# A four-layer graph network: counting by two small one-hots, keys ahead in the running maximum, and one product per tile in the first message stage

### What does this kernel compute?

```python
# x: 12500 nodes x 128; src, dst: 200000 edges, sorted by dst; blocks of 128 nodes
def layer0(H, src, dst, W, b):
    agg = segment_max(H[dst], src)                    # 0 where a node has no edge
    return concat([H, agg], 1) @ W.T + b
def layer1(x, src, dst, edge_features):               # edge_features: 200000 x 50
    h = silu(concat([x[src], x[dst], edge_features], 1) @ msg_W1 + msg_b1)      # 256 wide
    agg = segment_sum(h @ msg_W2 + msg_b2, dst)
    u = silu(concat([x, agg], 1) @ upd_W1 + upd_b1)
    return x + u @ upd_W2 + upd_b2
x = layernorm(x + layer0(x, ...)); x = layernorm(x + layer1(x, ...))
x = layernorm(x + layer2(x, ...)); x = layernorm(x + layer3(x, ...))
```

### What does the change do?

In count, eight tiles are compared at once, all on VectorE, with the tile number innermost in memory; the destination's block number is split into 13 x 8, and one product of the two small one-hots counts the pairs for eight tiles, whose diagonal is summed at the end. In max, the product that spreads the keys goes one step ahead of the transposes of the rows. In edge1, a tile's sum is one product of 256 columns with nodes on the partitions; the product with the edge features takes 64 rows for each tile of the pair and writes to a bank of its own; ScalarE makes the index copy and the second one-hot's copy; VectorE loads sixteen block numbers at once. In node1, the sums are transposed, evicted over themselves by ScalarE, and then multiplied as before.

```diff
 count (K = 8, NH = 13, NL = 8):
-            for k in range(2):
-                last = pool.tensor_scalar(ohd[b][:, 2 + k, :], S.iota_b[:, 0:HI], hi[b][:, k:k + 1], None, ALU.is_equal)
-    (ScalarE: act.activation of hi, dist, ohd, four per step)
+    v.tensor_copy(wide[:], S.iota_b[:].rearrange("p (n k) -> p n k", k=1).to_broadcast([P, P, K]))
-    for out, w, key in ((ohls, P, S.lo_b), (ohhs, HI, S.hi_b)):
-        last = v.tensor_tensor(out[b][:], S.iota_b[:, 0:w].rearrange("p (k n) -> p k n", k=1).to_broadcast([P, G, w]),
-                               over(key[:, 0, bass.ds(g * G, G)], G, w), ALU.is_equal)
+    for out, w, key in ((ohls, P, S.lo_b[:, 0, t]), (ohhs, HI, S.hi_b[:, 0, t]),
+                        (ohdh, NH, dst_b[:, 0, t]), (ohdl, NL, dst_b[:, 1, t])):
+        last = v.tensor_tensor(out[b][:], wide[:, 0:w, :],
+                               key.rearrange("p (a k) -> p a k", a=1).to_broadcast([P, w, K]), ALU.is_equal)
...
-    pe.matmul(psD[b % 2][:, 0:G * HI], ones_b[:], ohd[b][:].rearrange("p k h -> p (k h)"), start=False,
+    pe.matmul(psD[0][0:NH * K, 0:NL * K], ohdh[b][:].rearrange("p h k -> p (h k)"),
+              ohdl[b][:].rearrange("p l k -> p (l k)"), start=False,
...
 max:
+                    wait(pe, s_down[o], n)
+                    for k in range(W):
+                        last = pe.matmul(ps_k[b % 2][:, k:W * P:W], mark[b][:, k:k + 1].to_broadcast([P, P]), S.ident_b[:],
+                                         start=True, stop=True)
+                    last.then_inc(s_k[b], 1)
+                elif s == 1:
...
-            runs(GT, [0, 1], NB, pe, step)
+            runs(GT, [0, 1, 2], NB, pe, step)
...
 edge1:
+        psH = [ph.ctx.enter_context(nc.psum_tensor(f"edge1_psH{k}", [P, G2, 2 * H], F32)) for k in range(2)]
...
+                    act.activation(ix[b][:], S.e_src[:, bass.ds(g * G2, G2)], ACT.Copy).then_inc(s_ix[b], 1)
...
-                    one_hot(v, oh[b % NB][:], S, S.e_dl, g)
+                    act.activation(oh[b % NB][:], ohb[b % 2][:], ACT.Copy).then_inc(s_hot[b], 1)
...
-                        last = pe.matmul(psH[b % 2][:, c], eT[b % 2][:], we[:, k, :], start=False, stop=True)
+                    for k in range(G2):
+                        c = slice(EP * k, EP * (k + 1))
+                        last = pe.matmul(psH[b % 2][:, k, 0:H], eT[b % 2][c, :], we[c, k, :], start=False, stop=True)
...
-                        for q in range(2):
-                            c = k * H + q * D
-                            last = pe.matmul(psA[b % 2][:, c:c + D], h[b % 2][:, k, q * D:(q + 1) * D],
-                                             oh[b % NB][:, k, :], start=True, stop=True)
+                        last = pe.matmul(psA[b % 2][:, k * H:(k + 1) * H], oh[b % NB][:, k, :], h[b % 2][:, k, :],
+                                         start=True, stop=True)
...
 node1:
+                    for k in range(n):
+                        last = pe.transpose(psT[q % 2][:, k * P:(k + 1) * P], agg[:, b0 + k, c * D:(c + 1) * D], S.ident[:])
...
+                    act.activation(agg[:, b0:b0 + n, c * D:(c + 1) * D],
+                                   psT[q % 2][:, 0:n * P].rearrange("p (k e) -> p k e", k=n), ACT.Copy).then_inc(s_Tc, 1)
```

More of the change, by code:

```diff
@@ L134, in count_phase @@
     with Phase(nc, "count") as ph:
-        G = 4
+        G, K, NH, NL = 4, 8, 13, 8
         zb = ph.sb("zb", [P, G * HI], BF16)
@@ L142, in count_phase @@
         f1 = ph.sb("f1", [P, TE])
-        hi_d = ph.sb("hi_d", [P, TE])
+        wide = ph.sb("wide", [P, P, K], BF16)
+        dst_b = ph.sb("dst_b", [P, 2, TE], BF16)
         ti = ph.sbs("ti", 2, [P, TE], I32)
[L145 to L149, removed]
+        ohls = ph.sbs("ohls", NB, [P, P, K], BF16)
+        ohhs = ph.sbs("ohhs", NB, [P, HI, K], BF16)
+        ohdh = ph.sbs("ohdh", NB, [P, NH, K], BF16)
+        ohdl = ph.sbs("ohdl", NB, [P, NL, K], BF16)
+        pairs = ph.sb("pairs", [P, NL, K])
+        spread = ph.sb("spread", [P, K, NH, NL])
         cnt = ph.sb("cnt", [P, G, HI])
@@ L271, in _ @@
             v.wait_ge(s_load, 144)
-            n = 11
+            v.wait_ge(s_key, 11)
+            v.tensor_copy(wide[:], S.iota_b[:].rearrange("p (n k) -> p n k", k=1).to_broadcast([P, P, K])).then_inc(s_key, 1)
+            n = 12
             for q, t in enumerate((S.src_key, dst_key)):
@@ L281, in _ @@
                 v.wait_ge(s_key, n)
-            v.tensor_copy(hi_d[:], S.hi_b[:, 1, :]).then_inc(s_key, 1)
+            v.tensor_scalar(ti[0][:], ti[1][:], 3, None, ALU.logical_shift_right).then_inc(s_key, 1)
+            v.wait_ge(s_key, n + 1)
+            v.tensor_scalar(ti[1][:], ti[1][:], NL - 1, None, ALU.bitwise_and).then_inc(s_key, 1)
             v.tensor_scalar(f0[:], types[:], 0.0, None, ALU.is_equal).then_inc(s_key, 1)
-            v.wait_ge(s_key, n + 2)
+            v.wait_ge(s_key, n + 3)
+            for q in range(2):
+                v.tensor_copy(dst_b[:, q, :], ti[q][:]).then_inc(s_key, 1)
             v.scalar_tensor_tensor(f1[:], S.lo_b[:, 1, :], 1.0, f0[:], ALU.add, ALU.mult).then_inc(s_key, 1)
-            v.wait_ge(s_key, n + 3)
+            v.wait_ge(s_key, n + 6)
             v.tensor_scalar(S.dst_lo0[:], f1[:], -1.0, None, ALU.add)
@@ L294, in step @@
                 last.then_inc(s_oh[b], 1)
-            runs(TE // G, [0], NB, v, step)
+            runs(TE // K, [0], NB, v, step)
             v.wait_ge(s_hist, 1)
             v.tensor_copy(cnt[:], psS[:, 0:G * HI].rearrange("p (k h) -> p k h", k=G)).then_inc(s_sum, 1)
-            for q in range(2):
+            v.tensor_copy(pairs[0:NH * K], psD[0][0:NH * K, 0:NL * K].rearrange("p (l k) -> p l k", l=NL)).then_inc(s_sum, 1)
+            v.wait_ge(s_sum, 2)
+            own = S.ident[0:NH * K, 0:NH * K].rearrange("p (h k) -> p h k", h=NH)
@@ L300, in _ @@
+            for k in range(K):
+                v.tensor_tensor(spread[0:NH * K, k, :, :],
+                                pairs[0:NH * K, :, k].rearrange("p (a l) -> p a l", a=1).to_broadcast([NH * K, NH, NL]),
+                                own[:, :, k].rearrange("p (h a) -> p h a", a=1).to_broadcast([NH * K, NH, NL]),
+                                ALU.mult).then_inc(s_spread, 1)
+            for q, bank in enumerate((psA, psB)):
+                v.wait_ge(s_tot, q + 1)
                 v.tensor_copy(tot8[:, q * G:(q + 1) * G, :],
-                              psD[q][:, 0:G * HI].rearrange("p (k h) -> p k h", k=G)).then_inc(s_sum, 1)
@@ L302, in _ @@
-            v.wait_ge(s_sum, 3)
+                              bank[:, 0:G * NH * NL].rearrange("p (k h) -> p k h", k=G)[:, :, 0:HI]).then_inc(s_sum, 1)
+            v.wait_ge(s_sum, 4)
             v.tensor_reduce(both[:, 0, :], cnt[:].rearrange("p k h -> p h k"), AX.X, ALU.add).then_inc(s_sum, 1)
             v.tensor_reduce(both[:, 1, :], tot8[:].rearrange("p k h -> p h k"), AX.X, ALU.add).then_inc(s_sum, 1)
-            v.wait_ge(s_sum, 5)
+            v.wait_ge(s_sum, 6)
             v.tensor_scalar(toti[:], both[:, 1, 0:NBLK], 127.0, None, ALU.add).then_inc(s_scan, 1)
@@ L371, in step @@
             def step(s, g, b, r):
[L372 to L376, removed]
-                pe.matmul(psD[b % 2][:, 0:G * HI], ones_b[:], ohd[b][:].rearrange("p k h -> p (k h)"), start=False,
+                pe.wait_ge(s_oh[b], r + 1)
+                for k in range(K):
+                    pe.matmul(psS[:, k % G * HI:(k % G + 1) * HI], ohls[b][:, :, k], ohhs[b][:, :, k], start=False,
+                              stop=False, skip_group_check=True)
+                pe.matmul(psD[0][0:NH * K, 0:NL * K], ohdh[b][:].rearrange("p h k -> p (h k)"),
+                          ohdl[b][:].rearrange("p l k -> p (l k)"), start=False,
                           stop=False, skip_group_check=True).then_inc(s_free[b], 1)
-            runs(TE // G, [0], NB, pe, step)
+            runs(TE // K, [0], NB, pe, step)
             for bank in (psS, *psD):
@@ L382, in _ @@
             last.then_inc(s_hist, 1)
-            pe.wait_ge(s_sum, 5)
+            pe.wait_ge(s_spread, K)
+            for q, bank in enumerate((psA, psB)):
+                pe.matmul(bank[:, 0:G * NH * NL], ones[0:NH * K, :],
+                          spread[0:NH * K, q * G:(q + 1) * G, :, :].rearrange("p k h l -> p (k h l)"),
+                          start=True, stop=True).then_inc(s_tot, 1)
+            pe.wait_ge(s_sum, 6)
             pe.matmul(psA[:, 0:NBLK], ones[:], both[:, 0, 0:NBLK], start=True, stop=True)
@@ L772, in max_phase @@
         s_z = ph.sem("s_z")
+        s_k = ph.sems("s_k")
         block = ph.block()
@@ L804, in step @@
                 if s == 0:
-                    act.wait_ge(s_x[b], r + 1)
+                    act.wait_ge(s_k[b], r + 1)
                     wait(act, s_run[b], r)
@@ L811, in step @@
                     act.activation(back[b][:], ps_o[b % 2][:, :], ACT.Copy).then_inc(s_back[b], 1)
-            runs(GT, [0, 2], NB, act, step)
```

(79 more changed lines are left out.)

20 lines of the change are left out of this document (9 added, 11 removed).

### What did one profiled run look like?

The page is one execution under the profiler, slowest core; times in us unless marked ns, Lnnn a source line. Parts: engine busy times, 40 slices in busy tenths (PEclk is TensorE's granted clock), DMA queues, the critical chain, the costliest instruction groups (busy, mean ns, idle before and its releaser), DMA issues. The chain is left out here.

```text
span 16179.3 us, 247413 instructions
## 1 busy us (share of the span) xinstructions
PE 9474.0 (59%) x54753; PEld 7569.9 (47%) x54950; DVE 8173.1 (51%) x20048; ACT 4346.6 (27%) x13907; POOL 9110.9 (56%) x9951
## 2 busy tenths in 40 slices
PE   4555555533333368788888888666666675333333
PEld 2244444433333357677777776444444464222223
DVE  6666666633333346565656564555555543333334
ACT  6522222210000035433333333333333332000001
POOL 9866666666666643455545552455555523666664
PEclk9977777766666689899999999777777766555555
DMA  4022222222222258555555554111111121111113
GB/s 162 8 40 40 41 40 40 40 57 66 65 65 65 63 172 281 176 155 154 156 152 156 154 155 104 43 41 40 41 41 41 41 27 47 43 42 42 43 43 49
DMA packets 2004067, 1307.23 MB, mean 81 GB/s; under 512 B 1477267, under 2 KB 1755599, under 8 KB 2003970
## 3 DMA queue, kind: packets, MB, share of 16 engines
q1 hardware_dynamic: 1679682, 604.85, 15.9%
q0 software_dynamic: 324288, 701.18, 15.3%
HBM read 939.12 MB, written 372.83 MB: 81 GB/s over the span
## 5 line engine op out<-in xcount | busy, mean ns | idle before, releaser
L1113 POOL DMA_INDIRECT edge_fs<-tab_a,edge_ix x1664 | 1572.7, 945 | 1611.2 <-DVE edge_ix L1210 1118.7
L2059 POOL DMA_INDIRECT edge_ys<-tab,edge_ix x1664 | 1577.6, 948 | 1388.0 <-ACT edge_dl L2050 837.2
L1605 POOL DMA_INDIRECT edge_sv<-tab,edge_ix x1664 | 1622.8, 975 | 1298.4 <-ACT edge_dl L1620 790.8
L465 POOL DMA_INDIRECT records<-place_pl,place_place x1568 | 1577.7, 1006 | 1030.2 <-issue 990.1
L642 POOL DMA_INDIRECT by_src<-send_row,send_pl x1664 | 1661.9, 999 | 837.6 <-issue 828.3
L2103 PE MATMUL edge_psA<-edge_ys,edge_oh 128*128 128x128 f32 x3328 | 861.4, 440 | 1731.1 <-DVE edge_oh L2083 720.6
L2103 PEld LDWEIGHTS edge_psA<-edge_ys,edge_oh 128*128 128x128 f32 x3328 | 740.9, 328 | 1851.6 <-DVE agg L2092 1310.8
L735 PE MATMUL send_psX<-x_res,send_ohT 128*128 x3328 | 702.4, 377 | 1527.3 <-DVE send_ohT L679 1237.7
L1720 PE MATMUL edge_psA<-edge_oh,edge_m 128*128 128x128 f32 x6656 | 1137.2, 335 | 476.5 <-issue 273.2
L1257 PE MATMUL edge_psH<-edge_fd,edge_ohT 128*128 128x256 f32 x3328 | 1065.0, 402 | 526.3 <-ACT edge_eT L1237 238.4
L735 PEld LDWEIGHTS send_psX<-x_res,send_ohT 128*128 128x128 f32 x3328 | 612.4, 275 | 1583.9 <-issue 1583.6
(11 more groups left out here) (345 smaller groups left out, 24103.4 us busy)
## 6 DMA issues: line engine op xcount, KB each, us to landing
edge_fd<-tab_b SPq DMA_DIRECT2D x1664, 128.0 KB
max_row<-by_src SPq DMA_DIRECT2D x392, 256.0 KB
running<-max_back POOLq DMA_DIRECT2D x392, 256.0 KB
records<-count_tmpl SPq DMA_DIRECT2D x64, 858.0 KB
send_pl<-records SPq DMA_DIRECT2D x416, 132.0 KB
edge_pl<-records SPq DMA_DIRECT2D x832, 50.0 KB
place_pl<-in_edge_attr SPq DMA_DIRECT2D x390, 100.0 KB
by_src<-send_row,send_pl POOLq DMA_INDIRECT x1664
```

What stands on the lines that cost most here:

```text
L465: pool.indirect_dma_start(S.records[:], bass.IndirectOffsetOnAxis(ap=place[b][:, k:k + 1], axis=0), pl[b][:, k, :], None, bounds_check=bou ...
L1113: pool.indirect_dma_start(rows[b % len(rows)][:, k, :], None, table[:], bass.IndirectOffsetOnAxis(ap=ix[b][:, k:k + 1], axis=0)).then_inc( ...
L1605: pool.indirect_dma_start(sv[b % NSV][:, k, :], None, S.tab_2[:], bass.IndirectOffsetOnAxis(ap=ix[b % NSV][:, k:k + 1], axis=0)).then_inc( ...
L2059: pool.indirect_dma_start(ys[b][:, k, :], None, table, bass.IndirectOffsetOnAxis(ap=ix[b][:, k:k + 1], axis=0)).then_inc(s_got[b], 16)
```

### How long did it take before?

| | |
|---|---|
| median of 3 runs | 13726.96 us (13718.14 to 13733.4) |
| span of the profiled execution | 16179.3 us |
| PE busy | 9474.0 us (59%) |
| PEld busy | 7569.9 us (47%) |
| DVE busy | 8173.1 us (51%) |
| ACT busy | 4346.6 us (27%) |
| POOL busy | 9110.9 us (56%) |

### What was expected?

Touched stages were taken as bound by different engines in turn: GpSimd in count, TensorE in the message and node stages. Terms -295, -330, +60 and -35 sum to -600 us: 13130 us, range 12800 to 13430.

### Did it help?

Faster: a run takes 3.6% less time than it did.

The kernel after takes 13232.34 us (median of 4 runs, 13224.11 to 13237.77) against 13726.1 us before on the same chip: the ratio is 0.9638, 95% interval 0.9627 to 0.965, that is 494 us less.

What follows compares the result with a forecast made beforehand.

Steps and rivals of the forecast that it cites:

- count: Count stage: GpSimd's comparisons go to VectorE; loop from about 700 to 390 us, 15 us for setup and unfolding: -295 us.
- the running maximum: Maximum stage: leading keys shorten a chain but remove no work; TensorE busy 175 of 200 us: -35 us.
- the first message stage: First message stage: cheaper summing and feature products save 375 to 620 us over 832 pairs, some returning as waits: -330 us.
- the added transposes: Node stage after the first message stage: 196 transposes at 0.27 us added to a fully busy TensorE: +60 us.
- the old limit: Count loop before: GpSimd is the floor, with 784 comparisons of 895 ns; the loop lasts about 700 us.
- the new loop: Count loop after: VectorE compares 1984 elements per eight tiles in four instructions, 196 times, taken as 390 us.
- The summing products: First message stage: as many columns streamed as before with half the weight loads, 0.15 us saved from 1.06 us a pair.
- The 64-row products: First message stage: feature products on 64 rows may run side by side, saving 0.3 to 0.6 us of 1.20 a pair.
- strongest way to slower: First message stage: no overlap, and row changes empty the array, 0.5 us each, +830 us, about 14100 us; slower: chance 0.04.

### Why was the prediction right, and where its terms were not?

**The sum was near, the terms were not.** The forecast was 600 us less, with 12800 to 13430 us as the range; 494 us came, at 13232 us. That the sum came so near is luck in part, for errors of opposite sign met: count gave 390 us where 295 were forecast, the running maximum 98 where 35 were, the first message stage about 50 where 330 were, and the added transposes cost 46 where 60 were. 390 + 98 + 50 - 46 = 492.

**The main cause is the count stage.** With the new count stage alone the kernel fell from 13673 to 13283 us, 390 of 494 us; its stage went from 735 to about 350 us. Before, GpSimd was busy without a gap (670 of 670 us in the loop), with 784 comparisons of 895 ns for the 99-wide one-hots of half of the destination tiles. After, VectorE does all the comparing in less time than its own share took before (269 us busy in the new loop, 460 in the old): the destination's 99 block numbers are split into 13 and 8, and the operands lie contiguous. With the old order of operands in the two large comparisons, the stage took 499 us: 236 of the stage's 385 us come from leaving GpSimd, from the small one-hots and from eight tiles at a time, which weren't tried one by one, and 149 from the order.

The forecast had the old limit and the mechanism; the mis-sized term was the new loop, put at 390 us and measured at 293 us. Its 390 us are 2 us for each of 196 steps, of which the contiguous rate gave 1.34 us and the starts of small instructions the rest. A step takes 1.49 us, and VectorE is busy in 1.39 us of it. The rate was read from a row that does not show it: 1057 ns for 1568 elements was a comparison of f32 numbers with one number each, only its result 16-bit, so it is luck that 1.34 us came close. And the forecast took VectorE for the new limit, while TensorE is it, busy in all 285 us of the loop: its products with strided operands follow one another every 0.18 us, against 0.08 us with contiguous ones.

The Trainium skill, page "VectorE: DVE Perf Modes", section "Mode 2×_1P — pack two bf16 into one 32-bit read", says that in this mode an instruction on two tensors gives two results a cycle, and that the mode requires 16-bit data with a step of one, aligned to 4 bytes. This case agrees on the step: 1024 16-bit elements took 692 ns with contiguous operands and 1292 ns with one operand repeated along the inner dimension. The other two conditions were not varied here.

**The first message stage was the step that failed.** The forecast read TensorE at 83% there and took 0.45 to 0.75 us per pair off it, less a part for waits. Three things were wrong.

- The stage was read from an execution that was 18% longer than the timed runs. In an undisturbed trace the same stage takes 2662 us from the first gather to the last silu, not 3117, and TensorE is busy 95% of it. It was indeed limited by TensorE, so only what leaves TensorE counts, and 330 us of it did not leave.
- The summing products did not get cheaper. Two products of 256 columns are busy 857 us, four of 128 columns 880 us. When the four were put back, and the transposes in the node stage left with them, the kernel became 35 us faster than the kernel after: the stage moved by 3 us, and the 44 us that the node stage had grown by were saved. This part of the change is a loss by itself; the 0.15 us per pair forecast for it was put down to half the weight loads, but both forms stream the same columns, and twice as many loads took no time of the stage.
- The 64-row products were expected to save 0.3 to 0.6 us per pair. With them on 128 rows again, the kernel took 65 us more (0.08 us per pair; 58 us by the trace of that stage). They do overlap, their busy time falling by 269 us against that same kernel, but TensorE's weight loads stop for 0.33 us at each change between 128 and 64 rows, twice a pair, and the block of products is 0.13 us shorter, not 0.33. Over 832 pairs 0.13 us is about 110 us, and only about half of that shortened the stage: TensorE is busy in 92% of the new stage, in 95% of the old. The forecast's strongest way to slower named the change of rows, with 0.5 us each (its terms add up to about 14160 us, where it said 14100); it was real, at a smaller price, and took back most of the gain without turning it.

The Trainium skill, page "TensorEngine Tiling (Array Packing)", section "Tiling Modes", says that changing the tiling mode drains the engine. The trace agrees, with the two stops of 0.33 us in each pair; where all products use 128 rows, there is none ahead of the feature products' loads, and hardly any behind them. The same page, section "Overview", gives up to 2 times if the summed dimension is at most 64; here the feature products' records of a pair take 0.70 us in place of 1.03, and the block that they stand in shrank from 1.80 to 1.67 us.

With the new message and node stages alone, the kernel took 13668.7 against 13673.1 us, ratio 0.9996 (0.9987 to 1.0006): the largest part of the diff was worth nothing in sum. The 64 rows are worth 58 to 65 us and the stage gained about 50 in all, which leaves no gain for the copies moved to ScalarE and the sixteen block numbers loaded at once; they weren't tried alone.

**The node stage** went as forecast: TensorE was nearly full in it (50 of 50 us in the stretch that the forecast read), 196 transposes were added, and it grew from 246 to about 291 us, 44 to 46 us against the 60 forecast.

**The running maximum** was mis-sized, at 35 us for 98 (the stage went from 750 to 651 us in the traces; it wasn't timed alone, but the new count, message and node stages leave 100 of the 494 us to it). The forecast held that keys ahead shorten a chain but remove no work, which is true, and gave the chain little because TensorE was busy in 175 of 200 us. But the rest counted: in the old stage TensorE stood idle 100 us ahead of transposing the scan's result back and 46 us ahead of the rows, and VectorE's scan waited 268 us for the copied keys. A kernel in which the keys only went ahead of the rows of their own group, with a signal of their own, had a stage of 662 us. There the scan waited 130 us for the copied keys, and its idle time fell by 87 us, as much as the stage. So the cause is mostly that ScalarE's copy of the keys no longer waits for the rows' transposes, and the scan begins earlier; the lead of a whole step adds about 12 us.

### What carries over to other kernels?

Compare the span of a profiled execution with the timed runs first; where it is much longer, no idle share of it can be spent, and a cheap variant of the kernel gives a clean trace of the same stage. In a stage that one engine fills, only the time that leaves that engine counts, measured from the start of its block to the next and not by busy time of overlapping instructions. An operand order that lets 16-bit comparisons run contiguous, and a split of a wide one-hot into two narrow ones, were worth more here than spreading the wide ones over three engines. But look at the engine that reads the result: the same order gave TensorE strided operands, and it became the new limit of the loop.

### What did the runs show of the hardware that was not expected?

- A change between 128-row and 64-row products stopped the weight loads for 0.33 us each way (277 us ahead of the 64-row loads in 832 pairs), while running two such products side by side took 0.33 us off a pair's records (1.03 to 0.70 us) and only 0.13 us off the block around them.
- A product whose stationary and moving operands are read with a step of 8 elements showed 359 ns against 283 ns for contiguous ones, and followed the one before it after 0.18 against 0.08 us: the order that suits VectorE costs TensorE something.
- Four single-precision products of 128 columns and two of 256 took the same time of TensorE, 880 and 857 us, with twice the weight loads.
